# A decoder layer on one core: another order of the same steps on all engines

### What does this kernel compute?

```python
# x, ctx: 16 batches of 256 tokens x 256, float32; 16 heads of 16
x = layernorm(x + self_attn(x))        # one key and one value head shared by 16 query heads, causal
x = layernorm(x + cross_attn(x, ctx))  # q and k of each head normalised by their mean square
x = layernorm(x + ffn(x))              # signs of the weights, scale, bias, clip at 100
```

### What does the change do?

The four orders of the compute engines and that of SP are replaced. The steps, their waits and their tiles stay as they are. The place where a turn is cut also differs, so many lags differ by one with no difference in the cyclic order.

```diff
--- before.py
+++ after.py
@@ -45,32 +45,32 @@
 
 ORDER = {
     "SP": """
-kXstack:0@5 kXstack:1@5 qXstack:0@5 kXstack:2@5 qXstack:1@5 weights:1@3 qXstack:2@5 mS@3 qSstack:0@2 qSstack:1@2
-qSstack:2@2 weights:0@2 mX@5 loadR@3 loadC@3 store@7 loadX
+loadX loadR@3 kXstack:0@4 kXstack:1@4 kXstack:2@4 qXstack:0@4 qXstack:1@4 qXstack:2@4 mS@2 qSstack:0@1 qSstack:1@1
+qSstack:2@1 weights:0@1 mX@4 weights:1@1 loadC@2 store@6
 """,
     "PE": """
-maxS:0@2 maxS:1@2 maxS:2@2 qkX:0@5 qkX:1@5 qkX:2@5 maxS:3@2 t1S:0@3 qkX:3@5 maxS:4@2 qkX:4@5 t1S:1@3 qkX:5@5 qkX:6@5
-maxS:5@2 qkX:7@5 t2S@3 qkX:8@5 maxS:6@2 maxS:7@2 qkX:9@5 maxS:8@2 qkX:10@5 qkX:11@5 pvX:0@5 qkX:12@5 x2T@6 maxS:9@2
-qkX:13@5 qkX:14@5 qkX:15@5 maxS:10@2 qX@4 t3S@3 ffn@6 qS mS@2 pvX:1@5 kv:0@3 t1X:0@5 t1X:1@5 kv:1@3 maxX:0@4 qkS:0@2
-maxX:1@4 qkS:1@2 qkS:2@2 maxX:2@4 t2X@5 maxX:3@4 maxX:4@4 qkS:3@2 qkS:4@2 maxX:5@4 maxX:6@4 qkS:5@2 maxX:7@4 qkS:6@2
-t3X@5 qkS:7@2 qkS:8@2 maxX:8@4 maxX:9@4 maxX:10@4 qkS:9@2 qkS:10@2 maxX:11@4 qkS:11@2 maxX:12@4 pvS:0@2 x1T@3
-maxX:13@4 maxX:14@4 maxX:15@4 q@3 mX@4 kvS kX@3 vT@1 pvS:1@2
+maxX:13@5 maxX:14@5 pvS:0@3 maxX:15@5 x1T@4 vT@2 mX@5 q@4 pvS:1@3 maxS:0@2 qkX:0@5 qkX:1@5 maxS:1@2 qkX:2@5 maxS:2@2
+qkX:3@5 t1S:0@3 qkX:4@5 qkX:5@5 maxS:3@2 qkX:6@5 t1S:1@3 qkX:7@5 maxS:4@2 kvS@1 qkX:8@5 kX@4 qkX:9@5 qkX:10@5 qkX:11@5
+maxS:5@2 pvX:0@5 qkX:12@5 x2T@6 maxS:6@2 qkX:13@5 maxS:7@2 qkX:14@5 qkX:15@5 t2S@3 ffn@6 maxS:8@2 qX@4 maxS:9@2
+maxS:10@2 t3S@3 pvX:1@5 mS@2 qS t1X:0@5 t1X:1@5 kv:0@3 maxX:0@4 qkS:0@2 maxX:1@4 maxX:2@4 qkS:1@2 qkS:2@2 t2X@5
+maxX:3@4 qkS:3@2 qkS:4@2 maxX:4@4 maxX:5@4 qkS:5@2 maxX:6@4 maxX:7@4 qkS:6@2 kv:1@3 maxX:8@4 qkS:7@2 maxX:9@4 qkS:8@2
+qkS:9@2 maxX:10@4 maxX:11@4 qkS:10@2 maxX:12@4 t3X@5 qkS:11@2
 """,
     "ACT": """
-kX@4 kvT@1 otS:1@3 vS@2 expX:0@5 expX:1@5 expX:2@5 expX:3@5 expX:4@5 expX:5@5 expX:6@5 expX:7@5 expX:8@5 expX:9@5
-expX:10@5 kHigh@1 expX:11@5 t2S@3 expX:12@5 x2T@6 otX:0@5 kXMid@4 qX@4 expX:13@5 expX:14@5 expX:15@5 qXMid@4 mS@2
-otX:1@5 qS kv:0@3 kv:1@3 expS:0@2 expS:1@2 expS:2@2 t2X@5 expS:3@2 expS:4@2 expS:5@2 kSq@3 expS:6@2 expS:7@2 expS:8@2
-x1T@3 expS:9@2 kMid@1 expS:10@2 expS:11@2 otS:0@2 mX@4 q@3 qMid qSq@3
+kv:1@4 expS:7@3 expS:8@3 kSq@4 expS:9@3 expS:10@3 expS:11@3 qMid@1 x1T@4 mX@5 otS:0@3 kMid@2 q@4 qSq@4 vS@2 otS:1@3
+expX:0@5 expX:1@5 expX:2@5 expX:3@5 expX:4@5 expX:5@5 expX:6@5 expX:7@5 expX:8@5 kvT@1 expX:9@5 expX:10@5 expX:11@5
+kX@4 otX:0@5 expX:12@5 x2T@6 kXMid@4 t2S@3 expX:13@5 qX@4 expX:14@5 kHigh@1 expX:15@5 qXMid@4 mS@2 otX:1@5 qS kv:0@3
+expS:0@2 expS:1@2 expS:2@2 t2X@5 expS:3@2 expS:4@2 expS:5@2 expS:6@2
 """,
     "DVE": """
-ln3@7 qN@4 maxS:7@2 maxS:8@2 maxS:9@2 kXLow@4 maxS:10@2 setGamma@3 qXRest@4 sum1@3 fBias@6 qXLow@4 fClip@6 qLow@1
-fSum@6 mS@2 stats1@3 qRest kRest@1 t1X:0@5 aggr1@3 setFfn@2 t1X:1@5 stats3@6 aggr3@6 maxX:0@4 maxX:1@4 maxX:2@4
-maxX:3@4 maxX:4@4 maxX:5@4 maxX:6@4 kSum@3 maxX:7@4 sum2@5 maxX:8@4 ln1@3 maxX:9@4 maxX:10@4 maxX:11@4 maxX:12@4
-maxX:13@4 maxX:14@4 maxX:15@4 kN@3 mX@4 stats2@5 kLow@1 qSum@3 kXRest@3 maxS:0@1 maxS:1@1 maxS:2@1 maxS:3@1 t1S:0@2
-aggr2@5 maxS:4@1 t1S:1@2 maxS:5@1 maxS:6@1 ln2@5
+maxX:15@5 kSum@4 mX@5 stats2@6 qLow@1 aggr2@6 kLow@2 ln3@7 qSum@4 maxS:0@2 maxS:1@2 maxS:2@2 t1S:0@3 kN@4 maxS:3@2
+t1S:1@3 maxS:4@2 ln2@6 kXRest@4 maxS:5@2 maxS:6@2 qN@4 kXLow@4 maxS:7@2 fBias@6 maxS:8@2 qXRest@4 fClip@6 maxS:9@2
+maxS:10@2 fSum@6 stats3@6 qXLow@4 mS@2 sum1@3 stats1@3 aggr3@6 t1X:0@5 aggr1@3 qRest t1X:1@5 maxX:0@4 maxX:1@4
+maxX:2@4 maxX:3@4 setFfn@2 maxX:4@4 maxX:5@4 kRest@1 maxX:6@4 maxX:7@4 maxX:8@4 maxX:9@4 maxX:10@4 maxX:11@4 maxX:12@4
+sum2@5 ln1@3 maxX:13@4 setGamma@2 maxX:14@4
 """,
     "POOL": """
-rstd1@1 mask:0 mask:1 mask:2 rsK@1 mask:3 mask:4 mask:5 rsQ@1 rstd2@3 vX:0@1 vX:1@1 rstd3@3
+mask:1@1 mask:2@1 rstd1@2 mask:3@1 mask:4@1 mask:5@1 rsK@2 rstd2@4 rsQ@2 vX:0@2 rstd3@4 vX:1@2 mask:0
 """,
 }
```

### What does the profiler show before the change?

The page is one execution under the profiler, slowest core; times in us unless marked ns, Lnnn a source line. Parts: engine busy times, 40 slices in busy tenths (PEclk is TensorE's granted clock), DMA queues, the critical chain, the costliest instruction groups (busy, mean ns, idle before and its releaser), DMA issues. The chain is left out here.

```text
span 721.5 us, 15836 instructions
## 1 busy us (share of the span) xinstructions
PE 654.3 (91%) x5488; PEld 447.3 (62%) x5488; DVE 547.3 (76%) x1160; ACT 428.9 (59%) x849; POOL 331.3 (46%) x306
## 2 busy tenths in 40 slices
PE   5788899999999999999999999999999999977683
PEld 4354566676767576676767675767766666634341
DVE  2463886979798888989797988889888978674623
ACT  2326476757667485757577675857576757644140
POOL 3207481817373553728082735537282818362001
PEclk9698999999999999999999999999999999997675
DMA  4323233332413233242424132322423231303000
GB/s 138 97 66 99 78 91 90 89 90 52 135 51 94 74 91 86 75 119 75 119 56 137 46 104 68 91 81 80 115 75 105 75 104 31 104 2 103 16 1 29
DMA packets 64511, 58.31 MB, mean 81 GB/s; under 512 B 9136, under 2 KB 64176, under 8 KB 64432
## 3 DMA queue, kind: packets, MB, share of 16 engines
q1 hardware_dynamic: 64432, 57.31, 28.2%
HBM read 14.81 MB, written 4.19 MB: 26 GB/s over the span
## 5 line engine op out<-in xcount | busy, mean ns | idle before, releaser
L854 DVE TENSOR_REDUCE peakX<-work 128x2 f32<-128x512 f32 x256 | 158.7, 681 | 6.3 <-PE work L446 5.0
L719 ACT ACTIVATE ptX<-score 128x512 f32<-128x512 f32 x256 | 135.7, 608 | 33.7 <-PE score L488 32.7
L842 DVE TENSOR_REDUCE peakS<-work 128x2 f32<-128x512 f32 (+3 forms) x176 | 105.6, 635 | 25.7 <-PE work L432 25.6
L711 ACT ACTIVATE ptS<-score 128x512 f32<-128x512 f32 x192 | 105.0, 619 | 7.0 <-PE score L471 6.9
L1077 POOL TENSOR_SCALAR_AFFINE_SELECT ptS<-ptS 128x512 f32<-128x512 f32 (+1 forms) x96 | 87.1, 920 | 35.3 <-ACT ptS L711 34.1
L446 PE MATMUL work<-kaX,qaX 96*128 96x256 bf16 x512 | 89.5, 278 | 9.1 <-DVE peakX L854 4.2
L488 PE MATMUL score<-qaX,kaX 98*128 98x256 bf16 x512 | 86.0, 283 | 7.4 <-DMA qaX<-negX 6.5
L1099 POOL COPY vaX<-kvraw 128x256 f32<-128x256 f32 x32 | 12.9, 431 | 172.8 <-PE out_bank L528 172.8
L1091 POOL TENSOR_TENSOR q_rsq<-q_msq,halfpow 128x32 f32<-128x32 f32 x16 | 87.0, 5436 | 2.6 <-POOL q_msq L1086 0.4
L1091 POOL TENSOR_TENSOR k_rsq<-k_msq,halfpow 128x32 f32<-128x32 f32 x16 | 86.9, 5433 | 2.3
L446 PEld LDWEIGHTS work<-kaX,qaX 96*128 96x128 bf16 x512 | 43.7, 99 | 56.9 <-DVE peakX L854 21.1
(11 more groups left out here) (115 smaller groups left out, 1218.6 us busy)
## 6 DMA issues: line engine op xcount, KB each, us to landing
qaS<-partS SPq DMA_DIRECT2D x96, 128.0 KB, 2.4
kaX<-k_parts SPq DMA_DIRECT2D x96, 128.0 KB, 2.4
qaX<-q_parts SPq DMA_DIRECT2D x96, 128.0 KB, 2.4
xT<-in_xT SPq DMA_DIRECT2D x16, 256.0 KB, 3.1
ctxT<-in_ctxT SPq DMA_DIRECT2D x16, 256.0 KB, 3.1
x_res<-in_x SPq DMA_DIRECT2D x16, 256.0 KB, 3.1
out<-x SPq DMA_DIRECT2D x16, 256.0 KB, 2.2
wkvx<-in_wkv SPq DMA_DIRECT2D x1, 512.0 KB, 5.6
```

What stands on the lines that cost most here:

```text
L711: act.activation(dst, score_of(b, "S", c)[:, :], ACT.Exp, scale=SCALE)\
L719: act.activation(ptX[:, kt, h:h + 2, :].rearrange("p h q -> p (h q)"), score_of(b, "X", c)[:, :], ACT.Exp, scale=SCALE).then_inc(signal["e ...
L842: dve.tensor_reduce(peak["S"][:, 0:HC * BLOCKS].rearrange("p (x i) -> p i x", i=BLOCKS)[:, i, x:x + n], w[:, 0:n * keys].rearrange("p (j k ...
L854: dve.tensor_reduce(top[:, t, h:h + 2], w[:, :].rearrange("p (h k) -> p h k", h=2), AX.X, ALU.max).then_inc(w.drained, 1)
```

### What were the times without the change?

| what | value |
|---|---|
| time, median of 3 (lowest to highest) | 725.98 us (724.38 to 727.94) |
| the profiled execution: its own time, its span | 723.18 us, 721.5 us |
| PE busy | 654.3 us (91%) |
| DVE busy | 547.3 us (76%) |
| ACT busy | 428.9 us (59%) |
| POOL busy | 331.3 us (46%) |
| chain that ended last: share of PE | 3%, of DVE 1%, all others 0% |
| DVE reduction of one maxX tile (L854), mean of 256 | 681 ns |

### What happened to the run time?

Slower: a run takes 0.55% more time than it did.

The new order takes 730.29 us (724.74 to 733.42) against 725.86 us (722.17 to 728.79) for the order before, a ratio of 1.0055 with a 95% interval of 1.0038 to 1.0071: slower by about half a per cent. The profiled execution took 730.20 us, with a span of 728.5 us.

A forecast was written before the change was run, and what follows sets the result against it. TensorE was taken to bound the kernel while the pipeline is full. From 726.0 us, 6.2 us of saved waits came off and 2.0 us for shorter cover was added, giving 721.8 us, range 710 to 736 us.

The forecast's parts named there:

- TensorE bounds the full pipeline: From 250 to 400 us TensorE is busy 146.33 of 150 us; only 3.67 us, about 2.4%, can be won there.
- the waits ahead of the second transpose of the self attention: TensorE's 13 waits for VectorE's normalisation, 6.2 us, should go because five scores and more now stand in between.
- the shorter cover of the maximum rows of the cross attention: Cover from the maxima's transpose to the first cross-attention score falls from 4.0 to 3.5 us; 3.2 to 3.5 needed, just fits.
- the transpose of the maxima: Follows the last maximum tile by two transposes, less than VectorE's 681 ns reduction; with the shorter cover 0.13 us a turn, 2 us.
- the filling and the draining of the pipeline: At the kernel's start and end, dependent chains keep their cyclic order almost everywhere; nothing was counted for either.
- The strongest way to slower: Maximum rows land late and their transpose awaits its reduction: 0.8 us a turn, about 733 us; slower by over 0.5% had 0.29.

### Why was the prediction wrong?

The kernel came out at 730.3 us; 721.8 us was forecast, faster, and it was slower by half a per cent. The main cause is that the new order makes the last step of the first layer-norm on VectorE (two instructions that subtract the mean and scale) run at the same time as a masking select on GpSimd. The pair of instructions takes 1.75 us instead of 0.73, in 13 of 16 turns, directly ahead of the reductions and the transposes that TensorE waits for. Holding back that one select until the pair was done, with the order left as it was, took the kernel from 730.3 to 717.1 us.

Point by point:

- That TensorE bounds the full pipeline, and that about 2.4% can be won there: right. With the select held the full turns shorten from 39.6 us in the old order to 38.8 us, by 1.8%.
- That the waits ahead of the second transpose of the self attention, 6.2 us in 13, go: right. They vanished, and moving only that step in the old order gave 4.3 us (ratio 0.9936, 0.9913 to 0.996, so 2.9 to 6.3 us).
- That the shorter cover of the maximum rows of the cross attention just fits: right. The waits for these rows are 6.9 us against 6.5 before.
- That the transpose of the maxima, which now follows the last maximum tile by only two transposes, and the shorter cover together cost 0.13 us a turn, 2 us in all: this is the step that failed. The transpose of the maxima waits for VectorE in all 16 turns, 13.2 us in all where it was 2.0, and the transposes of x wait 8.1 us where it was 3.8: 15.5 us more. In full turns the first wait is 0.70 us. With the select held it is 0.34 us, which is the price of the short cover, already more than twice the forecast; the other 0.36 us, and all 0.20 us a turn ahead of the transposes of x, go with the overlap. The forecast took VectorE's work ahead of the wait as a fixed length and never asked what GpSimd does at that moment.
- That the filling and the draining of the pipeline change by nothing: wrong towards the end. The stretches are cut at the times at which the copies of the maximum rows of the cross attention are issued for a batch, in the profiled executions:

| stretch (us) | old order | new order | new, select held |
|---|---|---|---|
| start to the first batch's rows | 98.23 | 100.81 | 97.74 |
| first to 4th batch | 117.94 | 117.73 | 115.65 |
| 4th to 12th batch (8 full turns) | 316.54 | 318.00 | 310.76 |
| 12th to 16th batch | 147.00 | 152.36 | 148.64 |
| 16th batch to the end | 41.79 | 39.60 | 42.21 |

The start is 2.6 us longer and the end 2.2 us shorter, which nearly cancel. The new order loses 5.4 us over the 12th to 16th batches, of which 3.7 us go when the select is held; beside the remaining 1.6 us stand the transposes of the cross attention's output, which wait 3.8 us in all instead of 1.4 in both kernels of the new order; no run tests them. In the eight full turns the new order nearly breaks even (1.5 us more), since the wait that it saves (about 0.5 us a turn) pays for much of the ones that it makes. These are single executions: their spans differ by 7.0 us, the medians by 4.4.

The strongest way to slower that was named, 733 us, had the maxima's transpose waiting for its reduction and the maximum rows landing late, 0.8 us a turn together. The wait was the right one, 0.70 us a turn, but the rows' landing cost next to nothing new (0.4 us in all), and the select that makes up half of the wait was not in it: that 733 lies so near to 730.3 is in part luck.

With the select held, the waits ahead of the maxima's transpose and ahead of the transposes of x shrink by 8.7 us (13.2 to 7.7 and 8.1 to 4.9), while the time falls by 13.2 us and the span of the profiled execution by 13.5. TensorE's other waits shrink by 1.3 us together, and its busy sum by 3.1 us (654.0 to 650.9). The busy sum takes in short waits: over the eight full turns the transposes of token tiles, those of x among them, take 23.0 us in the new order and 21.0 us with the select held, counted from each start to the next without the listed waits, at equal counts. How much of this goes back to the overlap no run separates. It is also open why the kernel with the select held, at 717.1 us, lies below the forecast of 721.8 although the short cover cost more than was forecast.

That the two instructions contend is seen by the overlap and its removal; what they contend for is seen by no run here. The Trainium skill, on the page "SBUF — State Buffer", section "Who interferes with whom", has a rule for it: VectorE in a two-port mode, which tensor_scalar can enter, contends with GpSimd for a shared pair of ports; whichever issues first has the pair for its whole instruction, and the other "fully blocks". The trace agrees on the blocking by the select: the first instruction of the layer-norm pair takes 1.43 us instead of 0.40 and ends about 0.14 us behind the select. That it ran in a two-port mode no run shows.

Where the steps stand in the queues matters apart from that. With the output projection of the cross attention, the sum behind it and the last step of the first layer-norm put earlier, roughly as in the old order, the overlap was gone too (409 ns an instruction in the mean), but the kernel took 731.9 us, because VectorE then idled 1.48 us a turn, had eight steps on end behind that, and TensorE's maximum tiles waited 16.1 us for it in all.

### What carries over to other kernels?

When an order changes, check which GpSimd instruction now runs beside each VectorE instruction, not only how far apart producer and consumer stand: the same instruction may take three times as long at its new place. A group whose mean rises while its count and shape stay the same is the sign, and one wait that keeps the two apart is the test; it can also be the repair. On a path with a few tenths of a microsecond of slack, price the consumer's wait by everything that stands ahead of it on the producing engine.

### What did the runs show of the hardware?

What GpSimd ran made the difference. VectorE's float32 tensor_scalar of 128x256 took 0.40 us inside a power of 5.43 us on GpSimd (30 of 96 instructions in the old order lay in one, 52 in the new, and none of them took more than 0.41 us), and up to 1.43 us beside a select of 1.19 us. The Trainium skill, on the page "SBUF — State Buffer", section "Who interferes with whom", says that whichever issues first gets the shared pair for the whole instruction. That does not fit the power here: the power had begun 1.26 us before and held nothing up. Nor was the earlier record the winner in the clash: in the turn shown the VectorE instruction is recorded from 332.48 us, the select from 332.58 us, and it was the VectorE instruction that was held up, while the select kept its 1.19 us. The profile's times on GpSimd are rough, so this does not settle which of the two was issued first.

The old order seems to have had a clash of its own, at a place where TensorE hardly waited for it (0.7 us in the whole run): the normalisation of the keys, a tensor_tensor with both inputs in SBUF, ran beside the selects in 15 of 16 turns there and took 1097 ns in the mean; in the new order it ran apart from them and took 683 ns.
